# Turning attention probabilities as 64-row tiles, in another place of the step

**Profiler page.** The page is one execution under the profiler, slowest core; times in us unless marked ns, Lnnn a source line. Parts: engine busy times, 40 slices in busy tenths (PEclk is TensorE's granted clock), DMA queues, the critical chain, the costliest instruction groups (busy, mean ns, idle before and its releaser), DMA issues.

```text
span 845.8 us, 25693 instructions
## 1 busy us (share of the span) xinstructions
PE 692.8 (82%) x10344; PEld 581.1 (69%) x10344; DVE 543.5 (64%) x1398; ACT 411.9 (49%) x974; POOL 321.7 (38%) x330
## 2 busy tenths in 40 slices
PE   5899999979999999999887696885189514997783
PEld 4677777868999989999876485663177413775662
DVE  6688999777887888788883163473044201684586
ACT  3576776545666666656552251652045301553342
POOL 3356755253433332222235644106600573005632
PEclk9999999999999999999995696997589955999897
DMA  8800000021000000000000105002123111011111
GB/s 264 243 3 3 3 3 3 3 70 46 21 21 28 27 9 9 10 13 9 9 13 26 38 12 147 17 24 66 47 76 110 48 53 50 26 52 42 51 43 62
DMA packets 52018, 38.10 MB, mean 45 GB/s; under 512 B 3904, under 2 KB 48448, under 8 KB 51904
## 3 DMA queue, kind: packets, MB, share of 16 engines
q1 hardware_dynamic: 47808, 28.07, 11.4%
q0 software_dynamic: 4096, 8.40, 3.3%
HBM read 19.94 MB, written 16.52 MB: 43 GB/s over the span
## 4 chain that ended last, share of the span: by engine, by line
PE 55%; issue 15%; DVE 11%; another core or an unknown queue 8%; POOL 7%; ACT 2%; POOLq 0%; DVEq 0%; ACTq 0%
POOL sa_prob L314 5%; PE banks L951 5%; PE banks L972 4%; PE banks L924 4%; PE banks L1081 4%; PE banks L925 3%; PE banks L926 3%; PE banks L961 3%; PE banks L1083 3%; PE banks L1082 2%; PE banks L936 2%; PE banks L1102 2%; PE banks L981 2%; PE banks L982 2%
## 5 line engine op out<-in xcount | busy, mean ns | idle before, releaser
L1569 POOL TENSOR_TENSOR ca_prob<-ca_prob,ca_rsum 128x1024 f32<-128x1024 f32 x32 | 61.0, 1906 | 198.7 <-DVE ca_rsum L1207 198.7
L1102 PE MATMUL banks<-w,ff_ht 128*128 (+1 forms) x220 | 50.0, 311 | 86.2 <-ACT ff_ht L1514 46.1
L1102 PEld LDWEIGHTS banks<-w,ff_ht 128*128 128x128 f32 x220 | 39.2, 204 | 110.0 <-issue 85.3
L1305 DVE TENSOR_TENSOR ff_hidden<-ff_gated,banks 128x256 f32<-128x256 f32 x110 | 46.1, 419 | 103.2 <-ACT ff_gated L1508 54.3
L1593 POOL DMA_INDIRECT ff_back<-y_sorted,rt_pos x64 | 61.3, 958 | 129.2 <-DMA y_sorted<-ff_rows 110.7
L314 POOL TENSOR_TENSOR sa_prob<-sa_logit,sa_top 128x512 f32<-128x512 f32 x64 | 65.5, 1044 | 70.7 <-DVE sa_top L262 70.7
L924 PE MATMUL banks<-ca_t_hi,ca_wqk 128*128 128x256 f32 x256 | 78.2, 305 | 4.2 <-issue 3.0
L1508 ACT ACTIVATE ff_gated<-banks 128x256 f32<-128x256 f32 x110 | 42.3, 385 | 80.1 <-PE banks L1083 53.7
L529 POOL DMA_INDIRECT x_sorted<-act,rt_pos x64 | 62.1, 970 | 45.8 <-DVE rt_pos L513 27.1
L926 PE MATMUL banks<-ca_t_lo,ca_wqk 128*128 128x256 f32 x256 | 73.5, 287 | 0.0
L925 PE MATMUL banks<-ca_t_hi,ca_wqk 128*128 128x256 f32 x256 | 73.5, 287 | 0.0
(11 more groups left out here) (202 smaller groups left out, 2049.3 us busy)
## 6 DMA issues: line engine op xcount, KB each, us to landing
ff_rows<-x_sorted SPq DMA_DIRECT2D x8, 512.0 KB, 6.5
y_sorted<-ff_rows SPq DMA_DIRECT2D x8, 512.0 KB, 3.3
x_sorted<-zeros SPq DMA_DIRECT2D x1, 2752.0 KB, 13.2
x_sorted<-zeros SPq DMA_DIRECT2D x1, 2240.0 KB, 19.6
ca_cn<-in_ctx SPq DMA_DIRECT2D x16, 128.0 KB, 2.2
ca_w_raw<-in_L_ffn_We SPq DMA_DIRECT2D x16, 128.0 KB, 2.2
out<-ff_total SPq DMA_DIRECT2D x7, 256.0 KB
w<-in_L_ffn_We SPq DMA_DIRECT2D x2, 512.0 KB, 4.9
```

The source lines that it names most:

```text
L1102: nc.tensor.matmul(y, ht[:, n % 2, 0:P], w2[:, ds(e, 1), 0, :], start=True, stop=False)
L1305: nc.vector.tensor_tensor(hidden[:, n % 2, :], gated[:, n % 2, :], ps_u[n % 2][:, FF:2 * FF], ALU.mult).then_inc(f["mul"], 1)
L1569: nc.gpsimd.tensor_tensor(heads(prob[:, p, :]), heads(prob[:, p, :]), over_keys(rsum[:, p, :]), ALU.mult).then_inc(s["norm"], 1)
```

**Starting point.**

- median of 3 runs: 845.83 us (845.49 to 855.81)
- profiled execution: 847.5 us, span 845.8 us
- TensorE matmul busy: 692.8 us (82%)
- VectorE busy: 543.5 us (64%)
- ScalarE busy: 411.9 us (49%)
- GpSimd busy: 321.7 us (38%)
- chain that ended last: PE 55%, issue 15%, DVE 11%

**Computes.**

```
x = layernorm(x + self_attention(x, Wqkv, Wout))
    # logits = q k^T / sqrt(8) + slope_h * (j - i), masked to j <= i; attn = softmax(logits); out = attn v; out @ Wout
x = layernorm(x + cross_attention(x, ctx, ctx, Wq, bq, Wk, bk, Wv, bv, Wu, bu))
    # attn = softmax(q k^T / sqrt(64)); merged = attn v; merged @ Wu + bu
x = layernorm(x + experts(x))   # (shared + the two best of eight, weighted) / 3
```

**Change tried.** In both attentions the probabilities are turned as tiles of 64 rows by 128 columns instead of 128 by 128: sixteen transposes a pair instead of eight. The two row halves of a column block (the two sequences) go to different banks, and the layout of the turned copy `pt` follows. ScalarE's copies now wait until all of a pair is turned. In a self-attention step the output projection stands ahead of the scores, and the key projection behind the turning. In a cross step the second pair's probabilities are turned directly behind the first pair's products, ahead of the last query and key projections, and ScalarE's copies and the order of the banks are moved to match.

```diff
@@ attend, self-attention
-                    ins = nc.tensor.matmul(summed[T * b:T * b + T, side ^ b, j, :], pt[r, P * j + T * b:P * j + T * b + T],
+                    ins = nc.tensor.matmul(summed[T * b:T * b + T, side ^ b, j, :], pt[r, 512 * b + T * j:512 * b + T * j + T],
                                            v[r, i % 4, 8 * b + j, :], start=True, stop=True)
@@ turn_prob, self-attention
             pe.wait_ge(s["logit"], min(i + 2, PAIRS))
+            if i >= 1:
+                pe.wait_ge(s["pt"], 2 * i)
             for half in range(2):
                 pe.wait_ge(s["prob"], 2 * i + half + 1)
-                if i >= 1:
-                    pe.wait_ge(s["pt"], 2 * i - 1 + half)
-                for j in range(4):
-                    n = 4 * half + j
-                    ins = nc.tensor.transpose(ps[:, half, P * j:P * j + P], prob[:, i % 2, P * n:P * n + P], ident[:, :])
+                for j in range(4 * half, 4 * half + 4):
+                    for b in range(2):
+                        r = slice(T * b, T * b + T)
+                        ins = nc.tensor.transpose(ps[:, b, T * j:T * j + T], prob[r, i % 2, P * j:P * j + P], ident[r, r])
                 ins.then_inc(s["pt_ps"], 1)
 
         def step(i):
+            if exists(i - 4):
+                project_out(i - 4)
             if exists(i):
                 scores(i)
-            if exists(i - 4):
-                project_out(i - 4)
             if exists(i - 2):
                 attend(i - 2)
+            if exists(i - 1):
+                turn_prob(i - 1)
             if exists(i + 1):
                 project_keys(i + 1)
-            if exists(i - 1):
-                turn_prob(i - 1)
             if exists(i + 1):
                 project_queries(i + 1)
@@ prob_in, self-attention
-                actv.wait_ge(s["pt_ps"], 2 * i + half + 1)
+                actv.wait_ge(s["pt_ps"], 2 * i + 2)
@@ order of the banks in a cross step
 FILLS = [("q", 0), ("k", 0), ("q", 1), ("k", 1), ("out", 0), ("pt", 0), ("pt", 1), ("x2", 0), ("q", 2), ("k", 2), ("av", 0), ("av", 1),
-         ("q", 3), ("k", 3), ("pt", 2), ("pt", 3), ("v", 0), ...
+         ("pt", 2), ("pt", 3), ("q", 3), ("k", 3), ("v", 0), ...
@@ turn_prob, cross-attention
                 pe.wait_ge(s["norm"], 2 * i + p + 1)
-                for part in range(2):
-                    take(pe, "pt", 2 * p + part)
-                    for j in range(4):
-                        c = P * (4 * part + j)
-                        ins = nc.tensor.transpose(to("pt", 2 * p + part)[:, P * j:P * j + P], prob[:, p, c:c + P], ident[:, :])
-                    ins.then_inc(s["pt_ps"], 1)
+                for b in range(2):
+                    take(pe, "pt", 2 * p + b)
+                for j in range(8):
+                    for b in range(2):
+                        r_ = slice(T * b, T * b + T)
+                        ins = nc.tensor.transpose(to("pt", 2 * p + b)[:, T * j:T * j + T], prob[r_, p, P * j:P * j + P], ident[r_, r_])
+                ins.then_inc(s["pt_ps"], 1)
@@ a cross step on TensorE
                     values(i - 1, 0, bank, take)
+                if i >= 1:
+                    turn_prob(i - 1, 1, bank, take)
                 project("q", i, 3)
                 project("k", i, 3)
-                if i >= 1:
-                    turn_prob(i - 1, 1, bank, take)
                 project_values(i, 0)
@@ a cross step on ScalarE
-                queries(i, 3)
                 if i >= 1:
                     prob_in(i - 1, 2, bank)
                     prob_in(i - 1, 3, bank)
+                queries(i, 3)
```

More of the change, by code:

```diff
@@ L702 @@
 FILLS = [("q", 0), ("k", 0), ("q", 1), ("k", 1), ("out", 0), ("pt", 0), ("pt", 1), ("x2", 0), ("q", 2), ("k", 2), ("av", 0), ("av", 1),
-         ("q", 3), ("k", 3), ("pt", 2), ("pt", 3), ("v", 0), ("v", 1), ("av", 2), ("av", 3), ("v", 2), ("v", 3), ("t", 0), ("y", 0)]
+         ("pt", 2), ("pt", 3), ("q", 3), ("k", 3), ("v", 0), ("v", 1), ("av", 2), ("av", 3), ("v", 2), ("v", 3), ("t", 0), ("y", 0)]
 LATE_FILLS = [("x2", 13), ("out", 14), ("pt", 0), ("pt", 1), ("av", 0), ("av", 1), ("pt", 2), ("pt", 3), ("av", 2), ("av", 3),
@@ L711, in cross_memory @@
     m = {"qk": sb("ca_qk", [P, 2, 8, 2 * P]), "v": sb("ca_v", [P, 2, 4, 512]), "prob": sb("ca_prob", [P, 2, H * T]),
-         "pt": sb("ca_pt", [P, 8, P])}
+         "pt": sb("ca_pt", [P, 2, 8, T])}
     m.update({n: sb("ca_" + n, [P, 2 * P]) for n in ("yt", "x2t")})
@@ L972, in values @@
                         ins = nc.tensor.matmul(to("av", 2 * p + b)[T * h2:T * h2 + T, T * j:T * j + T],
-                                               v[r_, i % 2, 2 * p + h2, HK * j:HK * j + HK], pt[r_, j, T * b:T * b + T],
+                                               v[r_, i % 2, 2 * p + h2, HK * j:HK * j + HK], pt[r_, b, j, :],
                                                start=True, stop=True)
@@ L1438, in prob_in @@
             def prob_in(i, n, to):
-                actv.wait_ge(s["pt_ps"], 4 * i + n + 1)
-                at = 4 * (n % 2)
-                nc.scalar.activation(pt[:, at:at + 4, :].rearrange("p j t -> p (j t)"), to("pt", n)[:, :], ACT.Copy).then_inc(s["pt"], 1)
+                actv.wait_ge(s["pt_ps"], 2 * i + n // 2 + 1)
+                nc.scalar.activation(pt[:, n % 2, :, :].rearrange("p j t -> p (j t)"), to("pt", n)[:, :], ACT.Copy).then_inc(s["pt"], 1)
             def values_high(i, n, to):
```

**Outcome.** Change in run time: +5.7%.

| | before | after |
|---|---|---|
| median | 846.75 us (10 runs, 843.46 to 855.81) | 918.31 us (10 runs, 891.16 to 932.87) |
| profiled execution | 847.5 us, span 845.8 us | 923.24 us, span 921.5 us |
| granted clock, mean over the span | 0.901 | 0.818 |
| TensorE matmul busy | 692.8 us (82%) | 753.5 us (82%) |
| VectorE busy | 543.5 us (64%) | 546.4 us (59%) |

The change makes the kernel slower: ratio 1.0566, 95% interval 1.0477 to 1.0656. The ratio compares the executions that lost least to the granted clock, so it is smaller than that of the medians (918.31 / 846.75 = 1.085).

What follows compares the result with a forecast made beforehand. Self-attention was taken as set by a loop from bias addition through transposes and ScalarE's copies to the scores, cross-attention by TensorE. 845.8 + 17 - 6 gave about 857 us; predicted 856 us, 840 to 867 for 8 cases in 10.

Steps and rivals of the forecast that it cites:

- The projection ahead of the scores makes them wait: Self-attention: scores inherit the output projection's wait and start 0.6 us later per step, about +17 us over 28 steps.
- ScalarE's output copy: Self-attention: with a shorter engine queue behind the transposes, the copy of the turned output comes perhaps 0.3 us earlier.
- The sum: Whole kernel: 845.8 + 17 - 6, about 857 us, with the expert stage untouched and no term for the granted clock.
- The strongest way to the other side: Self-attention scores lose nothing, VectorE's idle of some 0.2 us a step closes, cross-attention keeps 6 us: about 834 us.
- Cross-attention was to save 0.35 to 0.4 us a step: Cross-attention: halved transposes save some 0.8 us a step, 0.35 to 0.4 us net of shape changes, about -6 us over 16 steps.

**Why the prediction was wrong.**

The change made the kernel slower, 918.31 us against 846.75 us (ratio 1.0566, 1.0477 to 1.0656); forecast were 856 us with 867 us at most. The main cause is one move: in a self-attention step the output projection was put ahead of the scores. It makes TensorE wait for ScalarE's copy of the turned output and for an addition of VectorE that ends at about the same time, and with that idle time the granted clock of TensorE falls to half for long stretches. With that move alone in the kernel before, the time was 910.27 us; with that move alone undone in the changed kernel, 849.62 us. With the move left in and the idle time filled with useless transposes it was 868.31 us.

- **The projection ahead of the scores makes them wait (forecast 0.6 us a step, 28 steps, 17 us): near in size, and one wait was left out.** At full clock a step grew from 4.40 to 5.15 us, by 0.75 us: 28 steps of that are 21 us. With the wait filled with useless transposes, so that only the order costs, the kernel took 868.31 us, 22 us more than before. ScalarE's output copy did come 0.3 us earlier, as forecast: it started 3.79 us behind the bias addition before and 3.50 us behind it after. The projection started 3.93 us behind it, 0.01 us off the forecast. The term was too small because of where the scores land: they were put 0.30 us behind the projection's first load, and start 0.42 us behind it (87.10 and 87.52). The prediction named only ScalarE's copy. VectorE's addition of the previous pair's output ends at 86.99, the copy at 86.94, and the projection needs both. That addition starts 3.54 us behind the bias addition in both kernels, so a still earlier copy would have gained next to nothing in this order; that the forecast fits so well is in part luck.
- **The prediction priced every step at full clock. This is the step that failed, and it is the larger half of the loss.** The sum held a wait of TensorE and never asked what the clock does when an engine that was busy for 4.31 us of a step of 4.40 us begins to pause. After the change it was busy for 4.08 us of a step of 5.16 us, and the granted clock went from 1.00 to 0.50, that is from 2.4 to 1.2 GHz. A step at half clock takes 7.55 us instead of 5.15 us: the matmuls of the scores, for one, take 1.16 us there against 0.69 us. Over the same 27 steps the traces read 4.65 us a step before (31.77 to 157.29) and 6.95 us after (36.24 to 223.88), which is 62 us; the trace after is of an execution of 923.24 us, and the ten range from 891.16 to 932.87 us. With the pauses filled the same 27 steps averaged 5.23 us. The Trainium skill (TensorE: Matmul & The Clock Gate, "What's actually happening") says that the gate passes either half or all of the pulses according to how busy TensorE has lately been. The trace agrees on the two levels: its stretches stand at 1.00 or 0.50, and averages over a change lie between, as 0.68 for 46 to 50 us. The busy share in the profile does not settle the level by itself: with the projection back behind the scores, TensorE was busy for 20.00 of 20 us at 0.50.
- **The strongest way to the other side (the copy arrives in time, 834 us) did not happen.** With the projection back behind the scores the small tiles and the later key projection together did shorten a step to 4.15 us at full clock, as that rival wanted, but the time did not fall: 849.62 us, a ratio of 1.0014 (0.9988 to 1.0039). In its trace, of 854.88 us, a stretch at half clock took the gain back, and four of its 11 runs took 883 us or more.
- **Cross-attention was to save 0.35 to 0.4 us a step, 6 us in all: wrong.** A steady step of two pairs went from 19.55 to 19.52 us. The transposes of a pair fell from 0.90 to 0.57 us of weight loads, 0.33 us instead of the 0.4 us forecast. For the first pair the way from the loads of the turned output to those of the next transposes was 403.80 - 402.71 = 1.09 us before and 397.25 - 396.20 = 1.05 us after: the new changes of tile shape on both sides ate the saving. For the second pair, from the loads of the first pair's products to those of the scores, it was 410.35 - 406.06 = 4.29 us before and 403.78 - 399.54 = 4.24 us after. There ScalarE's two copies of the turned probabilities had been put ahead of its last query copy, and the scores waited 0.54 us for that copy, where they stood idle for 0.36 us before. The prediction left that reordering out. The Trainium skill (TensorEngine Tiling (Array Packing), "Key Properties") says that a change of tiling mode drains the engine; the trace fits that with 0.17 us of idle before the first pair's transposes. With the cross part of the change alone the kernel took 850.96 us, a ratio of 1.0052 (1.0013 to 1.0091), so nothing is gained by it.

**What to carry to other kernels.**

When an edit lets TensorE wait for another engine, price the step twice: once with the wait at full clock, and once with every TensorE duration at half clock, and read from the windows how busy it stays. Here a step longer by 0.75 us cost 22 us as long as the clock was held up, and 72 us in the median without that. Ask too what else the moved instruction waits for: here a second engine's result came within 0.05 us of the one that was priced. An instruction that waits for a late copy belongs behind the one whose inputs come early, even if the tile shapes alternate more for it; and a tile shape that halves a group of transposes pays only if the changes of shape on its two sides cost less than it saves.

**What was not expected of the hardware.**

- Pauses of under 1 us that come again in each step were enough for the clock of TensorE to fall to half: 0.84 and 0.43 us of idle weight loads in a step of 5.15 us. From 35.02 us to the fall after 47 us no pause of the weight loads was longer than 0.85 us. Eleven useless transposes a step kept it at 1.00 through nearly all of the stage and took the median from 918.31 to 868.31 us.
- With the projection alone moved and 128 by 128 tiles the clock changed inside every step, at 1.00 in one part and 0.50 in another, and the step settled at 6.8 to 6.9 us for the rest of the stage. With the 64-row tiles of the whole change the clock stayed at 0.50 through whole steps of 7.55 us, and from 161.86 us on it too changed inside steps, which then took 6.8 to 7.2 us.
- TensorE can be busy for all of a stretch and stay at the low clock: with the projection back behind the scores and the 64-row tiles, 20.00 of 20 us were busy between 40 and 60 us at 0.50. With 128 by 128 tiles in self-attention and only the cross part changed, it was busy for 12.00 of 12 us at 0.50 between 77 and 89 us, so the small tiles alone do not explain it. In four of 11 runs of the kernel with the projection back the time was 883 us or more; whether the small tiles have a share in those was not tried.
